# Centring weights in place, full pole tables, an earlier exponential and a class tile turned on TensorE, in a vision-tower kernel on one core

## What was changed

- The two tables `k_half` are written in full by the host, 128 rows of 512 values each, and loaded as plain two-dimensional copies. SyncE's order of small loads changes.
- ScalarE issues the eight loads of `W_base` and that of the identity ahead of all its other work; each block has a place of its own (`w_raw`), and is centred there, in place, so no block waits for a slot.
- The class tile's `h1` is not split over 1024 columns but over 8, by ScalarE and GpSimd, and spread. Its `u` is made at once.
- In the preparation ScalarE takes its operations in a new order: blocks 0 and 1 around the squares of the pole table, the first exponential earlier, blocks 2 to 5 centred by ScalarE (6 and 7 by GpSimd). ScalarE makes `cum_blocks` (8 operations with scale and bias); VectorE makes `prefix` in two operations; `sum_of_kernel` has two products in place of four. The sums of the reversed kernel go to `p_b`, so that they don't wait for `neg_cum`. GpSimd makes the planes 5 and 6 itself.
- In steps 0 and 1 the turns of blocks 4 to 7 and their splits stand at other places; the class tile's `h2` is turned by TensorE (8 transposes into `p_a`, then one copy), where a DMA and two ScalarE copies did it.
- In step 2 the large exponential stands ahead of the sine, where it stood behind `high_q`.

The core of the diff:

```diff
+    half = np.repeat(half.reshape(2, 2, L // 2), N, axis=1)
...
-        "k_half": half,
+        "k_half": np.concatenate([half[0], half[1]], 1),
...
-        w_raw = (res[:, 0, :], res[:, 1, :]) + tuple(early[:, 3 + i, :] for i in range(4)) + (res[:, 0, :], res[:, 1, :])
+        w_raw = (h2_bias[:, 0, :], h2_bias[:, 1, :], res[:, 0, :], res[:, 1, :]) + tuple(early[:, i, :] for i in (3, 5, 4, 6))
...
-            load(s4_cos, raw(a["k_half"], 0, [[LH, 2], [0, N], [1, LH]]), "ld_half")
-            load(s4_sin, raw(a["k_half"], L, [[LH, 2], [0, N], [1, LH]]), "ld_half")
+            load(s4_cos, a["k_half"][:, 0:LH], "ld_half")
+            load(s4_sin, a["k_half"][:, LH:L], "ld_half")
...
-            turn_h2(0)
             turn_h1(1)
...
             for bank in range(2):
-                blocks = slice(4 * bank, 4 * bank + 4)
-                o = p_a[:, 512 * bank:512 * bank + 512]
-                pe.matmul(o, ones[:, :], cum_blocks[:, 512 * bank:512 * bank + 512], start=True, stop=False)
-                last = pe.matmul(o, ones[:, :], bcast(prefix[:, blocks], 2, P), start=False, stop=True)
+                cols = slice(512 * bank, 512 * bank + 512)
+                last = pe.matmul(p_a[:, cols], ones[:, :], cum_blocks[:, cols], start=True, stop=True)
...
+                if n == 0:
+                    turn_w(6)
+                    pe.wait_ge(S["h2_s"], 2)
+                    for k in range(NB):
+                        last = pe.transpose(p_a[:, k * P:(k + 1) * P], h2[:, k * P:(k + 1) * P], ident)
+                    last.then_inc(S["h2_tr"], 1)
...
-                if i >= 2:
-                    act.wait_ge(S["w_tr"], i - 1)
-                act.activation(h2_bias[:, i % 2, :], w_raw[i], ACT.Identity, bias=w_mean[:, i:i + 1]).then_inc(S["w_cent_a"], 1)
+                act.activation(w_raw[i], w_raw[i], ACT.Identity, bias=w_mean[:, i:i + 1]).then_inc(S["w_cent_a"], 1)
...
+            def load_w(i):
+                act.dma_start(w_raw[i], a["w_base"][i * P:(i + 1) * P, :]).then_inc(S[f"ld_w{i}"], 16)
+
+            load_w(0)
+            act.dma_start(ident4[:, :], a["k_ident"]).then_inc(S["ld_const"], 16)
+            for i in range(1, NB):
+                load_w(i)
...
+            act.wait_ge(S["cum_in"], 1)
+            for r in range(NB):
+                last = act.activation(cum_blocks[:, r * P:(r + 1) * P], mask, ACT.Identity, scale=kern[:, r:r + 1],
+                                      bias=prefix[:, r:r + 1])
+            last.then_inc(S["cum_blk"], 1)
...
+                if n == 2:
+                    act.wait_ge(S["size_rest"], 2)
+                    act.activation(spare, spare, ACT.Exp).then_inc(S["rest_done"], 1)
...
                 if n is None or n < TILES - 2:
                     waves(t + 3)
...
                 if more:
                     high_q(t + 2)
-                if n == 2:
-                    act.wait_ge(S["size_rest"], 2)
-                    act.activation(spare, spare, ACT.Exp).then_inc(S["rest_done"], 1)
...
+                    if n == 0:
+                        low_w(4)
+                        low_w(5)
                     centre(0)
                     centre(1)
...
-                if n == 1:
-                    low_w(7)
                 if feed:
                     dve.wait_ge(S["ar_mm"], t)
```

More of the change, by code:

```diff
@@ L69, in shape_tables @@
     sign = np.where(np.arange(P) % 2, -1.0, 1.0)[:, None]
-    small = np.concatenate([half[0].reshape(P, NB), half[1].reshape(P, NB), twiddle.reshape(P, NB * 2 * NB), sign, mask], 1)
+    earlier = np.broadcast_to(np.tril(np.ones((NB, NB)), -1).reshape(1, -1), (P, NB * NB))
+    small = np.concatenate([half[0].reshape(P, NB), half[1].reshape(P, NB), twiddle.reshape(P, NB * 2 * NB), sign, mask, earlier], 1)
+    half = np.repeat(half.reshape(2, 2, L // 2), N, axis=1)
     return {
@@ L231, in build @@
         spare = size_flat[:, FIRST_HEADS * PW:]
-        g_hi_f, g_lo_f, cum_blocks = (early[:, i, :] for i in range(3))
+        g_hi_f, g_lo_f = (early[:, i, :] for i in range(2))
         first = g_hi_f[:, 0:EW + H + 11]
@@ L500, in _ @@
             turn_w(0)
+            pe.wait_ge(S["p_chain"], 1)
+            pe.wait_ge(S["ld_ar"], 16)
+            for k in range(NB):
+                last = pe.matmul(p_s[:, 256:256 + AR], ones[:, :], ar_raw[:, k, :], start=(k == 0), stop=(k == NB - 1))
+            last.then_inc(S["ar_mean"], 1)
             turn_w(1)
@@ L510, in _ @@
             last.then_inc(S["s4_sum"], 1)
+            turn_w(2)
             pe.wait_ge(S["s4_at"], 1)
@@ L519, in _ @@
             sum_of_kernel(pe)
[L520 to L524, removed]
+            turn_w(3)
+            pe.wait_ge(S["w_hi_s"], 3)
+            pe.wait_ge(S["w_lo_s"], 3)
             pe.wait_ge(S["k_back"], 16)
@@ L670, in _ @@
             centre_w(3)
+            mean_w(4)
+            high_w(2)
+            centre_w(4)
+            mean_w(5)
+            centre_w(5)
             def high_q(t):
@@ L1184, in residual @@
                                              op0=mul, op1=add).then_inc(S["h2_s"], 1)
+                if n == 1:
+                    low_w(7)
                 if cur:
@@ L1250, in _ @@
             own.start()
+            low_w(0)
             dve.wait_ge(S["turns"], 1)
             phases(1)
-            low_w(0)
-            low_w(1)
-            products(1, 1)
-            dve.wait_ge(S["h1hi"], 1)
-            dve.wait_ge(S["cum_mm"], 1)
-            dve.tensor_tensor(h1_lo[:, :, :], h1_t[:, :, :], h1_hi[:, :, :].bitcast(F32), sub).then_inc(S["h1lo"], 1)
+            for i in range(1, 4):
+                low_w(i)
             dve.wait_ge(S["t_hi_s"], 1)
@@ L1262, in _ @@
             dve.wait_ge(S["t_sum_hi_s"], 1)
-            dve.tensor_tensor(t_sum_lo[:, :], p_a[:, 0:5 * P], t_sum_hi[:, :].bitcast(F32), sub).then_inc(S["t_sum_done"], 1)
+            dve.tensor_tensor(t_sum_lo[:, :], p_b[:, 0:5 * P], t_sum_hi[:, :].bitcast(F32), sub).then_inc(S["t_sum_done"], 1)
+            products(1, 1)
             own.start()
             phases(2)
-            for i in range(2, 6):
-                low_w(i)
             dve.wait_ge(S["ld_bias"], 16)
```

229 lines of the change are left out of this document (112 added, 117 removed).

## What the kernel has to compute

```python
K = 2.0 * jnp.einsum('chn,hnl->chl', Cc, jnp.exp(dtA[:, :, None] * ell)).real     # h: rows from poles
h = jnp.concatenate([class_token, h], axis=1)
at_roots = c * (k00 - k01 * (1.0 / (1.0 + k11)) * k10); K = jnp.fft.ifft(at_roots, L).real
h = h + (irfft(rfft(layernorm(h)) * rfft(K)) + D[0] * layernorm(h))
z = layernorm(h)
base = einsum('bsd,od->bso', z, W_base) + b_base
weights = sparsemax(einsum('bsd,ed->bse', z, W_router) + b_router)
out = h + base + einsum('bser,bse,ero->bso', einsum('bsd,edr->bser', z, lora_A), weights, lora_B)
```

## The kernel as it stood

| what | value |
|---|---|
| median of three runs | 1556.26 us (1555.84 to 1556.61) |
| the profiled execution | 1558.57 us, its span 1556.8 us |
| PE busy | 1446.2 us, 93% |
| VectorE busy | 1199.9 us, 77% |
| ScalarE busy | 1054.4 us, 68% |
| GpSimd busy | 1087.0 us, 70% |

### Profiler output for the unedited kernel

One profiled execution on the slowest core, in us unless ns is written; L12 is line 12 of the kernel. 1 busy time (PEld: TensorE's weight loads), 2 busy tenths in 40 slices (PEclk: granted clock), 3 DMA queues, 4 the chain that ended last, 5 costly groups with the idle time before them and its releaser, 6 DMA issues.

```text
span 1556.8 us, 26173 instructions
## 1 busy us (share of the span) xinstructions
PE 1446.2 (93%) x8483; PEld 1377.2 (88%) x8483; DVE 1199.9 (77%) x2425; ACT 1054.4 (68%) x1009; POOL 1087.0 (70%) x1278
## 2 busy tenths in 40 slices
PE   2549899999999999999999999999999999999998
PEld 2449899999999999999999999999999999999998
DVE  6657678777887787778877877787778777877863
ACT  4446777677767776776677767766777677677661
POOL 4455677777777777777777777777777777777751
PEclk9969999999999999999999999999999999999999
DMA  6022343334333433343334333433343334333441
GB/s 206 19 46 51 65 85 71 74 74 86 72 74 76 86 71 74 74 85 74 74 75 87 71 74 74 84 74 74 74 86 72 74 74 84 74 74 74 82 81 42
DMA packets 291033, 118.40 MB, mean 76 GB/s; under 512 B 271997, under 2 KB 280710, under 8 KB 291014
## 3 DMA queue, kind: packets, MB, share of 16 engines
q1 hardware_dynamic: 291014, 118.16, 35.8%
HBM read 16.67 MB, written 33.82 MB: 32 GB/s over the span
## 4 chain that ended last, share of the span: by engine, by line
DVE 45%; ACT 25%; issue 14%; PE 12%; DMA 1%; POOL 1%; ACTq 1%; DVEq 0%; SPq 0%; POOLq 0%
DVE st L1122 10%; ACT h L742 9%; ACT h_t L777 9%; DVE top_sums L1145 9%; DVE h_lo L1164 4%; DVE p_a L1177 3%; DVE h L1183 3%; DVE gate L1150 3%; PE p_f L454 2%; PE p_f L455 2%; PE p_f L456 2%; ACT L650 2%; DVE p_a L1198 2%; ACT L742 2%; ACT q_hi L675 1%
## 5 line engine op out<-in xcount | busy, mean ns | idle before, releaser
L454 PE MATMUL p_f<-wa_hi,h_hi 128*128 128x386 f32 (+1 forms) x1560 | 537.5, 345 | 12.3 <-DVE wa_lo L1093 10.5
L455 PE MATMUL p_f<-wa_lo,h_hi 128*128 128x386 f32 (+1 forms) x1560 | 531.8, 341 | 0.0
L456 PE MATMUL p_f<-wa_hi,h_lo 128*128 128x386 f32 (+1 forms) x1560 | 530.8, 340 | 0.0
L1122 DVE BATCH_NORM_STATS2 st<-h 128x6 f32<-128x512 f32 x260 | 167.3, 685 | 231.7 <-ACT h L742 225.1
L454 PEld LDWEIGHTS p_f<-wa_hi,h_hi 128*128 128x128 f32 x1560 | 299.3, 192 | 16.3 <-issue 12.8
L455 PEld LDWEIGHTS p_f<-wa_lo,h_hi 128*128 128x128 f32 x1560 | 296.3, 190 | 2.9
L456 PEld LDWEIGHTS p_f<-wa_hi,h_lo 128*128 128x128 f32 x1560 | 295.5, 189 | 0.0
L763 ACT ACTIVATE h_t<-h 128x2048 uint16<-128x2048 uint16 x65 | 124.3, 1912 | 206.7 <-DVE h L1183 206.7
L880 POOL TENSOR_TENSOR g_a<-g_a,g_b 128x1024 f32<-128x1024 f32 x64 | 154.0, 2406 | 39.8 <-DVE g_b L1137 39.7
L841 POOL TENSOR_TENSOR power<-wave,size 128x128 f32<-128x128 f32 x64 | 29.6, 463 | 204.5 <-ACT wave L650 200.6
L935 POOL TENSOR_TENSOR h_lo<-h_t,h_hi 128x1024 fp32r<-128x1024 f32 x65 | 158.0, 2430 | 13.5 <-ACT h_hi L780 13.5
(11 more groups left out here) (209 smaller groups left out, 3209.8 us busy)
## 6 DMA issues: line engine op xcount, KB each, us to landing
out<-res SPq DMA_DIRECT2D x129, 256.0 KB, 3.0
x_in<-in_x SPq DMA_DIRECT2D x64, 128.0 KB, 2.1
res<-in_w_base SPq DMA_DIRECT2D x4, 512.0 KB, 10.1
early<-in_w_base SPq DMA_DIRECT2D x4, 512.0 KB, 12.0
h_turned<-h_t SPq DMA_TRANSPOSE x65, 4.3
h_turned<-h_halves SPq DMA_TRANSPOSE x64, 4.3
biases<-in_biases SPq DMA_DIRECT2D x1, 552.0 KB, 13.3
size<-in_low_rank SPq DMA_DIRECT2D x1, 544.0 KB, 13.2
```

Source lines behind the costliest of these rows:

```text
L454: pe.matmul(o, x_hi, y_hi, start=start, stop=False)
L455: pe.matmul(o, x_hi, y_lo, start=False, stop=False)
L456: return pe.matmul(o, x_lo, y_hi, start=False, stop=stop)
L1122: ins = dve.bn_stats(st[:, s, half, :], src[:, 512 * half:512 * half + 512])
```

## Expected

The loop was taken as bound by a ring with ScalarE's table load at every second step's head, PE close behind. From 1558.57, less 41.7 (loop), 27.3 (ahead of step 4) and 2.3 (over the median): 1487 us, range 1472 to 1508.

## Timing with the edit

Change in run time: -4.2%.

| what | before | after |
|---|---|---|
| median of four runs, us | 1556.05 (1555.74 to 1556.61) | 1490.72 (1489.33 to 1491.88) |
| ratio to before, 95% interval | | 0.9579 (0.9563 to 0.9596) |
| the profiled execution, us | 1558.57, span 1556.8 | 1489.70, span 1487.9 |
| ScalarE busy, us | 1054.4 | 985.4 |

A forecast was written before the change was run, and what follows sets the result against it.

The forecast's parts named there:

- The loop: Steps 4 to 60: without table loads, 28 pairs of steps fall from 44.51 to 43.02 us, 41.7 us won.
- PE comes close behind: with the load gone it has work for the whole step: In the loop PE would be full without the load; if its busy 1216.85 us can't shrink, only 29.5 are won.
- Rival (c): Each removed load in the loop frees a second stall of its own length, capped at 51.2 us: total 1478, chance 0.03.
- The preparation: Up to VectorE's copy of the kernel: tables' wait of 7.3 us goes, squares give 2.8 back; -4.5, bounds -7.3 and 0.
- The weights' splits: Up to the class tile's `h2`: VectorE waits 5.1 us for ScalarE's splits, two blocks now done ahead; -4.5, bounds 0 and -7.
- The running sums: From the copy to `phases`: two products replace four and no longer wait for VectorE's splits; -6 us, bounds 0 and -10.
- The feed-forward part of step 1: With the last weight block split ahead of `stats`, it starts some 5 us earlier; -4 for the step, bounds 0 and -7.
- The class tile's turn: Before step 1's `stats`: `h2` turned by PE and copied once, not cut, sent and taken; -5 us, bounds 0 and -8.
- (a): Rival: only the loop and the exponential gain, the start hides what it wins: total 1511 us, chance 0.10.
- (b): Rival: the start wins by its far bounds, 42.6 us, as PE's clock rises with fewer pauses: total 1472, chance 0.08.
- (d): Rival: the table loads stay in the loop, only the start gains: total 1529 us, chance 0.03.
- (e): Rival, slower: shifted GpSimd work holds one more small VectorE operation a loop step, 2.29 us each: total 1629, chance 0.02.

The follow-up runs named there:

- the run with both edits: Changed kernel with SyncE issuing the weight loads, `low_rank` loaded right behind the first weight block, and the splits of blocks 4 and 5 earlier: 1484.03 us, ratio 0.9523.

## Review

### Why the prediction was right, and where it was not

The total came out 4 us from the forecast. Each kind of gain is there, but the errors of the terms have both signs and cancel in the sum, which the prediction could not know.

- **The loop** (41.7 forecast, 44.1 measured). The mechanism was the one named: no load is left, `h` follows `q_hi` by 0.31 in both steps, and the exponential alone does it, both ways. Only the size was off: 28 pairs gained 1.58 each in place of 1.49. The step was taken as 21.51 from the window directly behind the loop; it settles at 21.47. By this the even step of the earlier trace rows lost 1.46 and the odd step, with the load ahead of its sine, 0.10, where 0.06 was to be the most; the two loads were not tried one by one.
- **"PE comes close behind: with the load gone it has work for the whole step", and the lower bound of 29.5 "if PE's busy time can't shrink"**: wrong. PE's busy time did shrink, from 1216.85 to 1202.22 with the same 7170 records, and with 448 products less the loop stayed at 1202.48. The busy share was taken for work; the range's upper end, 1508, rested on it. Rival (c) was capped by the same floor; it fell for another reason, since a load costs about what the earlier trace rows show and not two lengths of it.
- **The preparation** (4.5 forecast, 2.4 measured). The tables' wait went as said. The squares' wait came at about its size (2.28 for 2.8), but not for the reason given, a weight block that lands 10 us behind its issue: the first two blocks landed 5.1 behind theirs (median, the page's part 6), and ScalarE waits for none of them here. What it waits for is the class token, whose split stands ahead of the squares:

```profile
11.47 0.21 ACT L664 ACTIVATE cls_hi<-top_sums 128x8 fp32r<-128x8 f32 x1 [4.88 <-DMA top_sums<-in_cls_t]
```

  When SyncE issues the weights, behind the small loads, ScalarE takes the token at 6.36, 5.1 earlier, and VectorE has no wait for the squares. The step that failed is "the idle engines of the earlier trace rows leave room": those two microseconds are at 11% before, but in the changed kernel they hold the weights:

```profile
4.00:6.00 2.00, 0.00 (x0) 0.00 (x0) 0.87 (x3) 0.69 (x1) 0.00 (x0) 1.00 1.06 405
```

  VectorE's first input came 1.7 later, and the rule of the Trainium skill that the prediction weighed and put aside was right here, in the term and in the run with short tables. In this place the run with `low_rank` early wins another 3.3 us.
- **The weights' splits** (4.5 forecast, 0.8 measured). The step that failed is "two of these blocks are now done ahead". They are, but block 4's split stood behind `phases(2)`, PE's turn of block 5 waited for it, so the waits fell only from 5.1 to 3.2. What two splits less saved, some 2.3, went to two of VectorE's products that had moved into this stretch (51.83 to 54.09), and `phases(2)` took 8.3 where it had taken 7.0. The run with earlier splits gives back 4.1.
- **The running sums** (6 forecast, 6.3 measured) came out right by errors that cancel. PE starts them 3.1 behind the copy in place of 7.2, which is 4.1 won where 2 were counted, and the products take 3.45 in place of 6.10, which is 2.65 where 4 were counted:

```profile
41.13 3.45 PE L454 MATMUL p_a<-h_turned,ones 128*128 128x512 f32 x4 [3.49 <-ACT h_turned L726]
```

- **The feed-forward part of step 1** (4 forecast, 4.7 measured) starts 3.1 behind `stats` in place of 7.9 (PE's timelines, 91.53 and 111.27), the "some 5 earlier" of the prediction, and **the exponential** (3.3 and 3.4) came as worked out; of these three only the last was tried alone. **The class tile's turn** (5 and 5.4 at the landmark) is worth 3.9 there when it is undone and 1.9 at step 4, so that a part of the 5.4 belongs to other edits and about half of the term is lost again before step 4.
- **The written-out end** gained 1.3 (124.9 to 123.6), where nothing was forecast. No run was made for it. The stretch from step 60 to the end varies as much among the other runs that have the same work there: 123.35 in the run with full tables alone, 125.28 in the run with both edits. So the 1.3 can't be told from chance.
- **The rivals.** (a) would have kept the landmarks of the start in place; they moved by 23.5. (b) would have moved them by 42.6; PE's granted clock at the start of the feed-forward part did rise, from 0.57 to 0.77 in a window of the same length (91.50 to 98.85), PE having stood 10.47 us ahead of it before and 3.42 now, but that step gained 4.7 and not its far bound of 7. (d) is out by the groups of ScalarE. For (e): the small VectorE operation of the earlier trace rows takes about as long as before, 2297 ns for 2286, and no second one joined it, as VectorE's busy time in the loop shows (996.24 against 998.30 in the earlier trace rows).

### What to carry to other kernels

A function used once, just ahead of a hardware loop, can put table loads into every pass of it, here two; look for loads in the groups of ScalarE and ask which function stood last at the loop's entry. A busy share of 100% on PE, and a chain that names it, are no proof of a bound: take some of its work away and see. When a wait is removed in a start-up, look at every queue for what stands ahead of the next thing needed, since the wait moves to the first load or the first product that happens to be in front.

### What the runs showed of the hardware that was not expected

- A loop in which PE shows 1202.22 us busy of 1202.22 runs as long with 1141.91.
- Tables whose loads had kept the 16 engines 11% busy came at 26.4 in place of 16.9 us when another engine issued weight loads beside them.
- Nine issues of loads took ScalarE 5.1 us of its own time (6.22 to 11.34).
- Two table loads of 1283 ns each cost 1.53 us a pair of steps together; read by the steps, nearly all of it is the load on the ring.
